# Halving the pixel columns in interleaved levels and finding the FFN maxima in six parts, in a one-layer ViT kernel on eight cores

**Profile.** The page is one execution under the profiler, slowest core; times in us unless marked ns, Lnnn a source line. Parts: engine busy times, 40 slices in busy tenths (PEclk is TensorE's granted clock), DMA queues, the critical chain, the costliest instruction groups (busy, mean ns, idle before and its releaser), DMA issues.

```text
span 66.7 us, 1227 instructions; the slowest of 8 cores (64.6 to 66.7 us)
## 1 busy us (share of the span) xinstructions
PE 52.4 (79%) x423; PEld 36.0 (54%) x423; DVE 42.7 (64%) x121; ACT 34.9 (52%) x90; POOL 27.5 (41%) x36
## 2 busy tenths in 40 slices
PE   1996347499694999659788999999599994999700
PEld 0331437398662535549676976766374751497300
DVE  3339788769272399797778378369522659439760
ACT  5221149413545184344955799895262579667020
POOL 6999339999549200000199429800000000009100
PEclk9999999999999657999999999999999999999999
DMA  0696999998600000000000000000000000000003
GB/s 0 168 284 116 212 343 288 326 318 324 254 4 0 0 0 5 5 0 0 10 0 0 0 0 0 0 0 0 10 0 0 0 0 0 0 0 0 0 2 116
DMA packets 1157, 4.64 MB, mean 70 GB/s; under 512 B 128, under 2 KB 384, under 8 KB 1024
## 3 DMA queue, kind: packets, MB, share of 16 engines
q1 hardware_dynamic: 1152, 4.58, 23.7%
HBM read 4.38 MB, written 0.20 MB: 69 GB/s over the span
## 4 chain that ended last, share of the span: by engine, by line
PE 50%; DVE 14%; DMA 11%; ACT 9%; POOL 5%; issue 4%; SPq 1%; DVEq 0%; POOLq 0%; ACTq 0%
DMA low<-in_low 11%; PE ps L491 6%; POOL pick_row L291 5%; PE ps L339 5%; PE ps L509 5%; PE ps L481 4%; PE ps L351 4%; PE ps L452 3%; DVE qg L951 2%; DVE rawmax L819 2%; PE ps L566 2%; PE ps L410 2%; ACT KK L616 2%; ACT gel L752 2%; DVE gel L943 2%
## 5 line engine op out<-in xcount | busy, mean ns | idle before, releaser
L339 PE MATMUL ps<-busy 128*128 128x512 bf16 x30 | 10.4, 509 | 1.4 <-DVE busy L769 1.4
L791 DVE COPY_PREDICATED ps<-upper,ps 128x96 f32<-128x96 int32 (+4 forms) x24 | 7.7, 323 | 3.1 <-PE ps L351 2.4
L351 PE MATMUL ps<-xp,pick_row 128*128 128x96 bf16 x126 | 6.3, 206 | 3.7 <-DVE xp L804 1.6
L329 POOL TENSOR_SCALAR gel<-gel,scal 128x256 int8<-128x256 f32 x2 | 2.1, 1051 | 16.8 <-ACT gel L752 16.8
L351 PEld LDWEIGHTS ps<-xp,pick_row 128*128 128x128 bf16 x126 | 5.6, 98 | 4.6 <-DVE xp L804 2.1
L731 ACT ACTIVATE prob<-ps 128x512 f32<-128x512 f32 x11 | 6.0, 596 | 3.7 <-PE ps L491 3.7
L902 DVE TENSOR_REDUCE shift<-ps 128x2 fp32r<-128x512 f32 x12 | 7.7, 684 | 0.4 <-PE ps L481 0.4
L291 POOL TENSOR_SCALAR pick_row<-low,early 128x512 bf16<-128x512 uint8 x4 | 6.7, 1686 | 2.1 <-DVE low L776 2.1
L310 POOL TENSOR_SCALAR ffn<-ffn,scal 128x768 f32<-128x768 f32 (+1 forms) x3 | 3.0, 1016 | 11.1 <-DVE scal L892 11.1
L339 PEld LDWEIGHTS ps<-busy 128*128 128x128 bf16 x30 | 3.6, 127 | 6.9 <-issue 4.7
L916 DVE TENSOR_TENSOR QS<-ps,Q 128x256 fp32r<-128x256 f32 x6 | 2.5, 423 | 3.9 <-PE ps L462 3.9
(11 more groups left out here) (164 smaller groups left out, 118.4 us busy)
## 6 DMA issues: line engine op xcount, KB each, us to landing
ffn<-in_ffn SPq DMA_DIRECT2D x1, 1344.0 KB, 15.3
tok<-in_tok SPq DMA_DIRECT2D x1, 928.5 KB, 10.2
qkv<-in_qkv SPq DMA_DIRECT2D x1, 674.0 KB, 12.3
low<-in_low SPq DMA_DIRECT2D x1, 512.0 KB, 7.3
early<-in_cst SPq DMA_DIRECT2D x1, 432.0 KB, 3.7
owt<-in_owt SPq DMA_DIRECT2D x1, 388.0 KB, 16.5
out<-yb SPq DMA_DIRECT2D x2, 96.0 KB, 1.7
```

Source lines behind the costliest of these rows:

```text
L339: mm(ps[:, bank, :], busy[:, 0:P], busy[:], start=True, stop=True)
L351: last = mm(o[:, (n - first) * P:(n - first) * P + XW], pick_row[:, n * P:(n + 1) * P], xp[:, part, level * XW:(level + 1) * XW], start=(p ...
L791: ins = v.copy_predicated(i[:, :, 0:w], upper[:, level, first:end].unsqueeze(2).to_broadcast([P, end - first, w]), i[:, :, w:2 * w])
```

**Starting point.**

| | before |
|---|---|
| time, median of 3 runs | 67.87 us (67.78 to 68.61) |
| the profiled execution | 68.47 us, span 66.7 us on the slowest core (core 6); the others 64.6 to 66.0 us |
| mean granted TensorE clock, by core | 0.946, 0.995, 0.992, 0.990, 0.993, 0.971, 0.974, 0.972 |
| busy, core 6 | PE 79%, DVE 64%, ACT 52%, POOL 41% |
| chain of waits, by engine | PE 50%, DVE 14%, DMA 11%, ACT 9%, POOL 5% |
| busy time 9 to 20 us, core 6 | PE 8.39 of 11.00 us, DVE 7.97, POOL 8.90 |
| busy time 37 to 47 us, core 6 | PE 9.98 of 10.00 us, DVE 6.48, ACT 8.59, POOL 3.98 |
| VectorE comparing 128x1024 places | 747 ns; GpSimd takes 1686 ns for 128x512 |

**Computes.**

```python
def _level(x, idx, W, b, p, gp):
    h = H // p
    t = x.reshape(Bsz, C, h, p, h, p).transpose(0, 2, 4, 3, 5, 1).reshape(Bsz, h * h, p * p * C)
    t = t[:, idx]
    t = t.reshape(Bsz, h * h // gp, gp * p * p * C)
    return t @ W.T + b
...
h = concatenate([level0, interp(level1), interp(level2)], -1) @ Wf.T + bf
h = h + attention(layernorm(h))        # q, k, v, softmax(q k^T / 4 + 1) v, output projection
h = h + ffn(layernorm(h))

def _quant_weight(W):
    scale = jnp.max(jnp.abs(W)) / 127.0     # one maximum over the whole matrix
    return _fq(W, scale, -127.0, 127.0)
def ffn(x):
    h = gelu(x @ _quant_weight(W1).T + b1)
    h = _fq(h, s_gelu, -128.0, 127.0)
    y = h @ _quant_weight(W2).T + b2
    return _fq(y, s_out, -128.0, 127.0)
```

**Modification.**

- VectorE does the halving as single levels and mixes the levels of neighbouring batches. It compares 16 groups of pixels (two comparisons) instead of 8; GpSimd compares 8 instead of 16 and does it ahead of two memsets of `KK`. TensorE and ScalarE take the first transposes and copies in another order.
- Each FFN maximum is taken in three parts, laid among other work of VectorE: before and among the projections and up to turn 1 of the attention loop. The transpose and the small matmul move from between the projections to turns 3 and 4, the scales follow in turn 4, and GpSimd adds the bias of V before it waits for them.
- The second half of V comes after the first scores instead of before them. `turn(0)` moves from turn 6 to turn 7, behind the last shift of queries and ahead of the last scores, together with the second half of `weigh(1)`; `normalise_heads(0)` moves to turn 7.
- Six more dummy matmuls: two after `pixels(2)`, four after the first `g0T`.
- Three small operands are padded with zeros to 128 partitions.

```diff
         oT = sb("oT", [P, 2, N])
-        rawmax = sb("rawmax", [P, 3])
-        small = sb("small", [2, 4])
-        ones = sb("ones", [2, P])
+        rawmax, topmax = sb("rawmax", [P, 2, 3]), sb("topmax", [P, 2])
+        small = sb("small", [P, 4])
+        ones = sb("ones", [P, P])
         scal = sb("scal", [P, 13])
         S_GELU, S_OUT, I_GELU, I_OUT, MAX1, MAX2, SC1, SC2, INV1, INV2, C2, CS, IC = range(13)
...
         w1A, w1D = sb("w1A", [P, HID], F32R), sb("w1D", [P, HID], F32R)
         w2q = sb("w2q", [P, FT, D], BF16)
@@ -177,21 +178,21 @@
 
         for b in range(BATCHES):
             plan(BANK_OF[b], "pixels", b)
-        plan(6, "w1f")
-        plan(6, "R")
-        for stage in ("t2", "o2", "t1"):
+        for stage in ("w1f", "o2", "R"):
+            plan(6, stage)
+        for stage in ("t2", "t1"):
             plan(7, stage)
         for t in range(TT):
             plan(4 + t, "g0T", t)
             plan(4 + t, "h", t)
-        plan(7, "maxT")
-        plan(7, "maxB")
         plan(0, "xA")
         plan(1, "xD")
         for n in (0, 2, 1, 3):
             plan((2, 3, 5, 6)[n], "proj", n)
         for t in range(TT):
             plan(7, "v", t)
+        plan(7, "maxT")
+        plan(7, "maxB")
         for s in range(PAIRS):
             plan(s % 2, "qk", s)
...
         LAG_ROWS, LAG_SCORES = 1, 2
         WEIGH_AT = {4: 0, 6: 1, 8: 2}
-        TURN_AT = {6: 0, 8: 1}
+        TURN_AT = {7: 0, 8: 1}
         STEPS = PAIRS + 3
+        MAX_AT = 3
...
+            gp.memset(small[:], 0.0).then_inc(small_zero, 1)
+            gp.memset(bs[:], 0.0).then_inc(bias_zero, 1)
+            pool.wait_ge(bias_zero, 1)
+            gp.memset(oT[E:P, 1, :], 0.0).then_inc(heads_zero, 1)
+            pool.wait_ge(heads_zero, 1)
+
+            gp.memset(spread[HALF:HALF + 1, 1, 0, :, :, 3, 0:1].bitcast(F32), 1.0).then_inc(key_ones, 1)
+            pool.wait_ge(loaded["cst"], 16)
+            pool.wait_ge(key_ones, 1)
+            pool.wait_ge(v_ones, 1)
+            pool.wait_ge(low0_cut, 1)
+            for b in (9, 10):
+                first, end = BATCH[b]
+                gp.tensor_scalar(pick_row[:, first * P:end * P], low0[:, (first - FIRST0) * P:(end - FIRST0) * P],
+                                 cst[:, C_ID_ROW:C_ID_ROW + 1], None, ALU.is_equal).then_inc(compared_by_pool, 1)
+
             gp.memset(KK[0:E, :, 1, :].bitcast(F32), 0.0).then_inc(zeros, 1)
             pool.wait_ge(zeros, 4)
-            pool.wait_ge(v_ones, 1)
+            pool.wait_ge(compared_by_pool, 2)
             gp.memset(KK[E:P, :, 0, :].bitcast(F32), 0.0).then_inc(zeros, 1)
             gp.memset(wlD[E:P, :].bitcast(F32), 0.0).then_inc(zeros, 1)
             pool.wait_ge(zeros, 6)
-
-            gp.memset(spread[HALF:HALF + 1, 1, 0, :, :, 3, 0:1].bitcast(F32), 1.0).then_inc(key_ones, 1)
-            pool.wait_ge(loaded["cst"], 16)
-            pool.wait_ge(key_ones, 1)
-            pool.wait_ge(low0_cut, 1)
-            for b in (5, 6, 9, 10):
-                first, end = BATCH[b]
-                gp.tensor_scalar(pick_row[:, first * P:end * P], low0[:, (first - FIRST0) * P:(end - FIRST0) * P],
-                                 cst[:, C_ID_ROW:C_ID_ROW + 1], None, ALU.is_equal).then_inc(compared_by_pool, 1)
             pool.wait_ge(loaded["tok"], 16)
             gp.tensor_copy(id_r[:], ident).then_inc(id_r_ready, 1)
             cols = ident[:, 0:HALF].rearrange("p (ih d) -> p ih d", d=DH)
...
+            for t in range(TT):
+                read(pool, "v", t)
+                gp.tensor_tensor(V[:, t, :, 0:DH], V[:, t, :, 0:DH], qkv[:, Q_BV:Q_BV + D].rearrange(
+                    "p (h d) -> p h d", h=HEADS), ALU.add).then_inc(values_ready, 1)
+
             pool.wait_ge(scales_ready, 1)
...
                 gp.tensor_scalar(w, u, -MAGIC, 1.0, ALU.add, ALU.mult).then_inc(quantised, 1)
-                if n == 0:
-
-                    for t in range(TT):
-                        read(pool, "v", t)
-                        gp.tensor_tensor(V[:, t, :, 0:DH], V[:, t, :, 0:DH], qkv[:, Q_BV:Q_BV + D].rearrange(
-                            "p (h d) -> p h d", h=HEADS), ALU.add).then_inc(values_ready, 1)
...
             pixels(2)
+            keep_clock(CLOCK_LOW)
             pe.wait_ge(compared, 2)
             pixels(3)
             pixels(4)
-            pe.wait_ge(compared_by_pool, 1)
+            pe.wait_ge(compared, 3)
             pixels(5)
-            pe.wait_ge(compared_by_pool, 2)
             pixels(6)
             pe.wait_ge(loaded["tok"], 16)
             read(pe, "pixels", 0)
             filled(nc.tensor.transpose(claim("t2")[0:K2, 0:P], G2t[:].rearrange("p j f -> p (j f)"), ident), "t2")
-            pe.wait_ge(picked_rows, 1)
-            pixels(7)
-            pe.wait_ge(picked_rows, 2)
-            pixels(8)
             o = claim("w1f")
             for g in range(G1):
                 last = mm(o[0:K1, g * D:(g + 1) * D], tok[0:E, T_W1 + g * K1:T_W1 + (g + 1) * K1],
                           tok[0:E, T_WF + D:T_WF + 2 * D], start=True, stop=True)
             filled(last, "w1f")
-            read(pe, "t2")
...
+            pe.wait_ge(picked_rows, 1)
+            pixels(7)
+            read(pe, "pixels", 1)
+            read(pe, "pixels", 2)
+            filled(nc.tensor.transpose(claim("t1")[0:K1, 0:P], G1t[:].rearrange("p j f -> p (j f)"), ident), "t1")
+            pe.wait_ge(picked_rows, 2)
+            pixels(8)
             o = claim("o2")
             for g in range(G2):
                 last = mm(o[0:E, 0:N2], tok[0:K2, T_W2 + g * E:T_W2 + (g + 1) * E],
                           t2T[:, g * N2:(g + 1) * N2], start=(g == 0), stop=(g == G2 - 1))
             filled(last, "o2")
-            read(pe, "pixels", 1)
-            read(pe, "pixels", 2)
-            filled(nc.tensor.transpose(claim("t1")[0:K1, 0:P], G1t[:].rearrange("p j f -> p (j f)"), ident), "t1")
-            pe.wait_ge(compared_by_pool, 3)
+            pe.wait_ge(compared_by_pool, 1)
             pixels(9)
-            pe.wait_ge(compared_by_pool, 4)
+            pe.wait_ge(compared_by_pool, 2)
             pixels(10)
...
                 filled(nc.tensor.transpose(claim("g0T", t)[0:F0, 0:P], G0[:, t * GP:(t + 1) * GP, :].rearrange(
                     "p n c -> p (n c)"), ident), "g0T", t)
+                if t == 0:
+                    keep_clock(CLOCK_TURN)
...
 
             projections(0)
-
-            pe.wait_ge(absmax, 2)
-            filled(nc.tensor.transpose(claim("maxT")[0:2, 0:P], rawmax[:, 0:2], ident), "maxT")
             projections(1)
             pe.wait_ge(spread_ready, len(Q_HIGH + Q_LOW + K_HIGH + K_LOW))
             pe.wait_ge(key_ones, 1)
@@ -533,26 +541,34 @@
                     spread_heads(T)
                 if 0 <= T - LAG_SCORES < PAIRS:
                     shift_queries(T - LAG_SCORES)
-                if T == 1:
-
+                if T == MAX_AT + 1:
                     pe.wait_ge(consts, 2)
+                    pe.wait_ge(small_zero, 1)
                     read(pe, "maxT")
                     filled(mm(claim("maxB")[:, 0:2], ones[:], small[:, 2:4], start=True, stop=True), "maxB")
                 if 0 <= T - LAG_ROWS < PAIRS:
                     row_scores(T - LAG_ROWS)
-                if T - LAG_ROWS in range(TT):
-                    values(T - LAG_ROWS)
+                if T == 1:
+                    values(0)
+                if T == STEPS - 2:
+                    turn(0)
+                    weigh(WEIGH_AT[T - 1], 1)
                 s = T - LAG_SCORES
                 if 0 <= s < PAIRS:
                     scores(s)
-                if T - 1 in WEIGH_AT:
+                if T == 2:
+                    values(1)
+                if T == MAX_AT:
+                    pe.wait_ge(top_ready, 1)
+                    filled(nc.tensor.transpose(claim("maxT")[0:2, 0:P], topmax[:], ident), "maxT")
+                if T - 1 in WEIGH_AT and T != STEPS - 2:
                     weigh(WEIGH_AT[T - 1], 1)
                 if T in WEIGH_AT:
                     weigh(WEIGH_AT[T], 0)
                     if T == STEPS - 1:
                         weigh(WEIGH_AT[T], 1)
-                if T in TURN_AT:
-                    turn(TURN_AT[T])
+                if T == STEPS - 1:
+                    turn(1)
 
             def heads_turned(stage, c, rows):
...
-            project_out(1, E)
+            pe.wait_ge(heads_zero, 1)
+            project_out(1, P)
...
             for t in range(TT):
-                mm(downs[t], ones[0:1, :], bs[:], start=True, stop=False)
...
             act.wait_ge(narrowed[0], 1)
             gathered(0, G2t[:], 16 * CH)
             pick(0)
-            act.wait_ge(narrowed[1], 1)
+            pick(1)
+            act.wait_ge(narrowed[1], 3)
             gathered(1, G1t[:, 0:4, :], 4 * CH)
             gathered(2, G1t[:, 4:8, :], 4 * CH)
-            pick(1)
-            act.wait_ge(narrowed[3], 1)
+            free(copy(t2T[:], take(act, "t2")[0:K2, 0:P]), "t2")
```

(154 more changed lines are left out.)

**Forecast.** Bound by the gather up to 23 us (comparisons and VectorE's halving in turns), TensorE full from 37 to 47 us; terms summed to 4.3 us, taken as 3.6: 64.3 us, range 62.9 to 66.0.

**Effect.** The edit saved 5.5% of the run time.

| | before | after |
|---|---|---|
| median of the timed runs | 67.83 us (4 runs, 67.75 to 68.61) | 64.22 us (4 runs, 64.03 to 64.29) |
| ratio after / before | | 0.9453, 95% interval 0.9414 to 0.9492 |
| the profiled execution | 68.47 us | 64.24 us |
| its spans, slowest and fastest core | 66.7 and 64.6 us | 62.4 and 60.1 us |
| busy, slowest core | PE 79%, DVE 64%, ACT 52%, POOL 41% | PE 82%, DVE 67%, ACT 56%, POOL 39% |

The kernel is 3.6 us faster. Executions in which one die ran visibly behind the other, or that took over 1.5% longer than the fastest of the same kernel, are left out of every ratio and of the measured times of the experiments, though a trace can be of one of them.

What follows compares the result with a forecast made beforehand.

Steps and rivals of the forecast that it cites:

- Gather: Before the first layer norm: fewer GpSimd comparisons, VectorE's halving ends near 18.8 instead of 20.4 us; gain 1.8 us.
- Dummies: Ten dummies before the norm's transposes take 3.53 us at low clock; four more ahead should hold it, about 0.9 us.
- Maxima: The 1.36 us reduction is on the chain ahead of the transpose that the second projections wait behind; 0.8 us gained.
- 0.2 us of small matmuls: One of the limits expected to take back part of the summed gain, sized at 0.2 us.
- V and turn: V behind scores: wait for V's copy and part of products gone, 0.4 us; turn: TensorE fills 0.78 us idle, 0.4 us.
- The sum: All terms together 4.3 us, taken as 3.6 us because some would be met by further limits.
- the next limits in line: ScalarE in the first turns, VectorE's added parts and 0.2 us of small matmuls cut 4.3 us to 3.6 us.
- The way to a slower kernel: Output projection: scales some 8 us later make GpSimd hold it, TensorE's clock falls, 69.5 us; chance of slower 0.04.

**Why the prediction held in time, and which of its steps did not.**

The prediction said 64.3 us and 64.22 was measured. The main cause of the gain is the gather: TensorE no longer waits there for GpSimd's comparisons, since VectorE makes two of GpSimd's four. From VectorE's cut of the loaded index bits to the end of the product `h`, the input of the first layer norm, a full-clock core took 14.19 us before and 12.38 after, half of the 3.6 us. With GpSimd comparing batches 5 and 6 again, and all else new, the kernel took 65.41 us instead of 64.22 and that stage 1.4 us more. The other 0.4 us of the stage was not tried by itself.

- *Gather, 1.8 us forecast.* 1.81 measured. The reason was only half right: it had VectorE's halving end last, from 20.4 to 18.8 us. In both kernels what ended last was TensorE's way through the product R, after which ScalarE copies R ahead of the last gathered pixels. The halving did end at 18.8 us, and nothing waited for it. With the levels in a row again the kernel took 64.4 us, and h came at most 0.15 us later: the interleaving saved 0.7 us of VectorE time off the chain.
- *Dummies, 0.9 us forecast as a gain of its own.* This is the step that failed. The prediction said that cores which kept their clock gain nothing here, and still put 0.9 us into its sum. They were priced from the slowest core of the profile before, whose ten dummies ran at 1.2 GHz, 3.53 us instead of 2.16. Its execution took 68.47 us, the typical one 67.83, and on a core at full clock the way from `h` to the norm's first transpose, which the dummies fill, is 2.1 us in both kernels. Added alone to the kernel before, the six dummies gave 0.1 to 0.6 us. Taken out of the new kernel they cost 1.6 us (65.8 us). The next point has a reason for most of the difference.
- *Maxima, 0.8 us forecast.* Before, each of the two FFN maxima was one VectorE reduction, of 1.75 and 1.36 us. The term was mis-sized: 1.65 us up to the end of the projections, less 0.6 us given back behind them, about 1.0 net, by the kernel with both maxima whole again. The prediction counted the second reduction only. On a core at full clock the first stood in the way too; VectorE's timeline of such a core, before:

```profile
23.58 1.75 DVE L819 TENSOR_REDUCE rawmax<-ffn 128x1 f32<-128x1536 f32 x1
25.24 0.41 DVE L859 TENSOR_TENSOR XB<-ps,XA 128x256 fp32r<-128x256 f32 x1
25.69 0.42 DVE L862 TENSOR_TENSOR XD<-ps,XD 64x256 fp32r<-64x256 f32 x1
```

and after:

```profile
22.64 0.68 DVE L855 TENSOR_REDUCE rawmax<-ffn 128x1 f32<-128x512 f32 x1
23.63 0.42 DVE L895 TENSOR_TENSOR XB<-ps,XA 128x256 fp32r<-128x256 f32 x1 [0.32 <-ACT XA L633]
```

Before, ScalarE began XA, its copy of the transposed features, at 24.16 us, but VectorE's XB, the rest of them, began only when the reduction let VectorE go, at 25.24. After, VectorE stands idle 0.32 us until XA comes. On the core that the prediction read, slow dummies made XA come 3.89 us behind h (26.93 - 23.04) instead of 2.74 (24.16 - 21.42), and that hid the reduction: XB waited 0.40 us for ScalarE. So in the kernel before a lost clock and the long reduction covered each other, and a core at low clock lost only 0.5 to 0.8 us in all. In the new kernel without the six dummies the way from `h` to the end of the projections was 0.8 to 1.2 us longer on the cores that lost the clock, and 0.2 to 0.5 us longer in the kernel before. That is read from the traces; no kernel with the whole reductions and without the dummies, all else new, was run. One core lost 2.0 us in the gather besides, which the covering does not explain.

- *Given back.* The loop from the first to the last scores grew from 11.50 to 12.41 us. The turn that took in the half of V grew by 0.65 us (1.82 to 2.47) and turn 4 by 0.58 us for the maxima, by the start of the scores (31.15, 33.62 and 36.37 us after; with the maxima whole again 31.31, 33.77 and 35.94); two later turns are 0.3 us shorter, 0.22 of it the last, where TensorE waits no more for the last shift. TensorE's timeline after, in turns 3 and 4:

```profile
34.50 0.27 PE L563 MATMUL ps<-tok,topmax 128*2 128x128 f32 x1
34.63 0.72 PE L463 MATMUL ps<-HL,spread 96*128 96x256 f32 x4
...
35.60 0.36 PE L548 MATMUL ps<-small,ones 128*128 128x2 f32 x2
```

  The prediction had 0.2 us of small matmuls here.
- *V and turn, 0.4 us each forecast.* About right: both put back cost 0.6 us in time and 0.75 us in the trace. Neither was put back alone.
- *The sum.* 4.3 us less 0.7 for the next limits in line gave 3.6. Too much for the dummies, too little for the maxima, and 0.20 us for the padding that it didn't see, met near the right number. That 64.3 came so close to 64.22 is luck in these terms.
- *The way to a slower kernel.* GpSimd got its scales in turn 4 and finished the residual's bias at 45.28 us on the slowest core; TensorE used it at 46.87, so there were 1.6 us to spare. GpSimd began on the scales 5.5 us later than before (38.59 against 33.12 us), not 8, and for the 69.5 us of this rival the prediction gave no sum.

**What to carry to other kernels.**

Price each term on a core that kept its clock, in stages counted from the event that differs between the cores (here the load's landing), and don't take the slowest core of one profile for the typical one. Before adding up terms, ask whether two of them wait at the same place: a long reduction and a slow clock that overlap each hide a part of what the other costs. And when a transfer of work shortens the longest wait of the fullest engine, the reordering of the others may be worth nothing, as the interleaving was here (at most 0.15 us).

**What the runs showed of the hardware.**

**Weight loads of a 64-row half began late.** The last stage gained 0.20 us, nearly all in the product with the output weights, where a 64-row half was padded with zeros to 128. Weight loads of core 1 before, and of core 2 after (start us, us, idle before in brackets):

```profile
50.48 0.62 PEld L566 LDWEIGHTS ps<-owt,oT 128*128 128x128 f32 x4 [0.17 <-ACT oT L616]
...
51.33 0.62 PEld L566 LDWEIGHTS ps<-owt,oT 64*128 64x128 f32 x4 [0.23 <-issue]
```

```profile
47.98 1.27 PEld L582 LDWEIGHTS ps<-owt,oT 128*128 128x128 f32 x8 [0.17 <-ACT oT L633]
```

The loads of the 64-row half began 0.23 us late; with 128 rows all eight follow each other, and the eight matmuls take 1.57 us instead of 1.76. The Trainium skill, "TensorE: Matmul & The Clock Gate", section "Step-by-step: what each phase is for", says that a load is pulled ahead of running matmuls when their row groups don't conflict or when it targets the background buffer; the trace shows a load that was late, and not which of the two conditions it missed. The padding wasn't undone by itself.

**The clock fell without a long stop.** In the new kernel without the six dummies core 0 ran at full clock to 17 us, was busy for 1.78 of the 2 us before that and 1.18 of the 2 us behind it (granted clock 0.92), and had 0.50 from 19 to 21 us although TensorE was busy for 1.78 us of them. Its longest stop ahead of the fall was 1.01 us. Core 3, with the same program and busy for 1.97 and 1.03 us of the first two stretches, kept 1.00. The Trainium skill, "TensorE: Matmul & The Clock Gate", section "What's actually happening", says that the throttled state is the default and activity releases it, with 1.2 and 2.4 GHz as the two levels; the trace agrees on the two levels, 0.50 and 1.00 being the lowest and highest values in these stretches. At the very start the row doesn't show the clock: the twelve opening dummies took 5.30 us on core 2 of the new kernel, 0.44 us each, where the ten at the norm took 0.22 us each, and both stretches are given as 1.00.

**A comparison on GpSimd is slower beside one on VectorE.** Of GpSimd's comparisons of 128x512 only the first differs. It took 2.07 us before, with one VectorE comparison beside it (0.74 us), and 2.22 us after, with two (0.74 and 0.93 us). All later ones took 1.54 to 1.56 us in both kernels, with VectorE's predicated copies beside them. So the mean on the profile's page, 1890 ns of two against 1686 ns of four, is in the main a matter of their number. With the second VectorE comparison left out again the first took 2.10 us. The Trainium skill, "GPSIMD Engine Reference", section "1. Specifications", has the two engines share their SBUF interfaces, with contention for some VectorE instructions; these numbers agree, though ScalarE reads the same bits in that time too, and no run separates them.
